# A two-layer graph attention kernel: more constant matmuls ahead of the first weights, two loads swapped on SP, one set of score matmuls divided over two steps

## The chip, the cores and the metric

One core of a Trainium2 chip runs the whole kernel. The metric is device time in microseconds of one execution; several executions are timed and the median is compared. A trace of one profiled execution is read beside them.

## The reference

For each of 64 graphs (128 nodes, 256 features) two graph attention layers, a residual and a layer norm:

```python
def gat_layer(x, mask, W, a_src, a_dst, bias, concat):
    xl = (x @ W).reshape(B, N, H, F)
    asrc = einsum('bnhf,hf->bnh', xl, a_src)
    adst = einsum('bnhf,hf->bnh', xl, a_dst)
    e = leaky_relu(asrc[:, :, None, :] + adst[:, None, :, :], 0.2)
    e = where(mask[..., None], e, -1e9)
    attn = softmax(e, axis=1)
    out = einsum('bsdh,bshf->bdhf', attn, xl)
    ...
mask = (adj > 0) | eye(N)
h = elu(gat_layer(x, mask, W1, att_src1, att_dst1, b1, concat=True))   # 4 heads of 128
h = gat_layer(h, mask, W2, att_src2, att_dst2, b2, concat=False)       # 1 head of 256
return layernorm(x + h)
```

## The kernel before

Each of the five engines runs its own hand-written program, a loop over steps t. In one step every engine works on several graphs at once, each at another stage: TensorE forms product1 (x times W1, 12 matmuls, in high and low parts) of graph t, transposes the mask of graph t-3 and the attention of graph t-6, forms combine1 of t-7, product2 of t-9 and combine2 of t-11. VectorE in step t makes the logits of t-4 (L522), then evicts xl(t) (xl_out, L496), takes the maximum of t-4 (max1, L539), makes the mask of t+2 (make_mask, L513), and so on. The order inside a step is written out by hand in each engine's `step`, so an instruction that waits holds up all that stands behind it on its engine. product1's PSUM tile has no second buffer: product1(t+1) waits until VectorE has evicted xl(t). VectorE's and TensorE's steps start at -4; VectorE makes masks 0 and 1 in steps -2 and -1, ahead of xl_out(0).

Ahead of the loop stands the setup of the weights. ScalarE's queue loads att1, the second half of W1T, the second half of W1 (by rows) and the attention rows of layer 2; SP's loads the first half of W1T, the first half of W1 and xT of the first two graphs, waits for W1T and att1 (L279), then issues adj(0), b1, xT(1), W2, adj(1), xT(2), adj(2), xT(3) and b2, where the number counts pairs of graphs. b1 and b2 are broadcast to all 128 partitions by the load.

TensorE first runs `keep_busy(WARM)` (L772): each call is one float32 matmul of a constant 128x128 tile of ones with itself (L629), whose result is never read. It then waits for W1T, multiplies it with the attention vectors (L778, 16 instructions in the trace), and runs two more calls. VectorE rounds the second half of W1 to its high part when it has arrived (L603), makes the low part (low_w1, L485), and only then copies W1T's products into the score columns of w1_hi (L607) and w1_lo (L609); product1(0) on TensorE waits for L607. ScalarE makes bias1 from b1 (L464), and VectorE's xl_out(0) waits for it.

Layer 2's weights are prepared inside the first steps: TensorE transposes W2 in step 1 (w2_transposes), multiplies it with layer 2's attention vectors in step 2 (layer2_scores, L645, 16 instructions), and forms column sums in step 5 (L622, L623). VectorE copies the scores into w2_hi and w2_lo (L473, L475) in its step 3. In steps 0, 3, 4 and 5 TensorE runs `keep_busy(2)` at the same place.

Of the kernel before, what the change touches and what calls it, by code (L numbers as in the profile page):

```python
# [5 lines left out]
P = 128  # L6
# [13 lines left out]
def after(eng, sem, count):  # L20

    if count > 0:
        eng.wait_ge(sem, count)


def gat_block_program(nc, x, xT, adj, W1, W1T, att1_cols, b1, W2, att2_b2, out):
# [2 lines left out]
    F, H, _ = att1_cols.shape  # L29
    HF = H * F  # L30
    DO = W2.shape[1]
    WARM = 6
    assert N == P and F == P and D % P == 0 and DO == D
    KC = D // P
    assert KC == 2
# [13 lines left out]
    with ctx:  # L49
        def sb(name, shape, dt=F32):  # L50
            return ctx.enter_context(nc.sbuf_tensor(name, shape, dt))
# [4 lines left out]
        def sem(name):  # L56
            return ctx.enter_context(nc.semaphore(name))
# [12 lines left out]
        b1_all = sb("b1_all", [P, HG, HH * F])  # L70
# [73 lines left out]
        b1_in = sem("b1_in")  # L144
# [72 lines left out]
        def live(g):  # L217
            return 0 <= g < B
# [9 lines left out]
        @block.sync  # L228
        def _(sp):
            def load_xT(q):  # L230
                slot = q % (RING // PAIR)
                after(sp, x_lo_done, q * PAIR + PAIR - RING)
                sp.dma_start(xT_sb[:, slot * PAIR:slot * PAIR + PAIR].rearrange("p g c n -> p g (c n)"),
                             xT[q]).then_inc(xT_in[slot], 16)

            def load_adj(q):
                slot = q % (RING // PAIR)
                after(sp, mask_done, q * PAIR + PAIR - RING)
                sp.dma_start(adj_sb[:, slot * PAIR:slot * PAIR + PAIR, :], adj[q]).then_inc(adj_in[slot], 16)

            def load_x(q):
                slot = q % (RING // PAIR)
                after(sp, resid_done, q * PAIR + PAIR - RING)
                sp.dma_start(x_sb[:, slot * PAIR:slot * PAIR + PAIR, :], x[q]).then_inc(x_in[slot], 16)

            def store(q):
                slot = q % 2
                sp.wait_ge(y_done, q * PAIR + PAIR)
                sp.dma_start(out[q], y_sb[:, slot * PAIR:slot * PAIR + PAIR, :]).then_inc(y_out[slot], 16)

            def table_out(g):
                sp.wait_ge(row_done, g + 1)
                sp.dma_start(score_table[g], row_sb[:, g % 3, :]).then_inc(table_in, 16)

            def spread_rows(g):
                sp.wait_ge(table_in, 16 * (g + 1))
                after(sp, logit1_done, g - 2)
                sp.dma_start(rows[:, g % 3].rearrange("p h n -> p (h n)"),
                             score_table[g].rearrange("h n -> (h n)").partition_broadcast(P)).then_inc(rows_in[g % 3], 16)

            def step(t):
                if live(t):
                    table_out(t)
                if t % PAIR == 0 and live(t + 4 * PAIR):
                    load_xT(t // PAIR + 4)
                if t % PAIR == 0 and live(t + 3 * PAIR):
                    load_adj(t // PAIR + 3)
                if t % PAIR == 0 and live(t - 6):
                    load_x((t - 6) // PAIR)
                if live(t):  # L270
                    spread_rows(t)
                if (t - STORE) % PAIR == PAIR - 1 and live(t - STORE):
                    store((t - STORE) // PAIR)

            sp.dma_start(w1T[:, 0:HH].rearrange("p h c k -> p (h c k)"), W1T[:, 0:HH * D]).then_inc(w1T_in, 16)
            sp.dma_start(w1[:, 0].rearrange("p j n -> p (j n)"), W1[0:P]).then_inc(w1_first_in, 16)
            load_xT(0)

            sp.wait_ge(w1T_in, 16 * 3)  # L279
            load_adj(0)  # L280
            sp.dma_start(b1_all[:].rearrange("p j n -> p (j n)"), b1.partition_broadcast(P)).then_inc(b1_in, 16)
            load_xT(1)
            sp.dma_start(w2[:], W2.rearrange("(h p) n -> p h n", p=P)).then_inc(w2_in, 16)
            load_adj(1)
            load_xT(2)
            load_adj(2)
            load_xT(3)
            sp.dma_start(b2_all[:], att2_b2[2 * D:3 * D].partition_broadcast(P)).then_inc(b2_in, 16)
            for t in range(0, STEPS):
                step(t)  # L290
            for s in y_out:
                sp.wait_ge(s, 16 * (PAIRS // 2))
# [176 lines left out]
        def _(dve):  # L469
# [22 lines left out]
            def xl_out(g):  # L492
                dve.wait_ge(xl_made, g + 1)
                if g == 0:
                    dve.wait_ge(bias1_ready, 1)
                nc.vector.tensor_tensor(xl[:, g % LR], ps_xl[:, :, 0:GW], bias1[:], ALU.add).then_inc(xl_done, 1)  # L496
# [19 lines left out]
            def logits1(g):  # L516
                dve.wait_ge(rows_in[g % 3], 16 * (g // 3 + 1))
                dve.wait_ge(mask_turned, g + 1)
                after(dve, lrelu1_done, g - 1)
                for h in range(H):  # L520
                    target = h % HH * HW + F + 1
                    last = nc.vector.scalar_tensor_tensor(logit1[:, g % 2, h], rows[:, g % 3, h], xl[:, g % LR, h // HH, target:target + 1], ps_mask,  # L522
                                                          ALU.add, ALU.add)
                last.then_inc(logit1_done, 1)
# [40 lines left out]
            def step(t):  # L565
                if live(t - 4):
                    logits1(t - 4)
                if live(t):
                    xl_out(t)
                if t == 3:  # L570
                    layer2_scores()
                if t == 6:
                    layer2_bias()
                if live(t - 12):
                    moments_begin(t - 12)
                if live(t - 11):
                    invert2(t - 11)
                if live(t - 12):
                    moments_end(t - 12)
                if live(t - 9):  # L580
                    xl2_out(t - 9)
                if live(t - 4):
                    max1(t - 4)
                if live(t - 15):
                    layer_norm(t - 15)
                if live(t - 5):
                    invert1(t - 5)
                if live(t + 2):
                    make_mask(t + 2)
                if live(t - 10):  # L590
                    max2(t - 10)
                if live(t - 7):
                    elu(t - 7)
                if live(t - 11):
                    residual(t - 11)
                if (t - 12) % PAIR == PAIR - 1 and live(t - 12):
                    variances((t - 12) // PAIR)
# [19 lines left out]
        def _(pe):  # L617
# [22 lines left out]
            def layer2_scores(heads):  # L640
                pe.wait_ge(att2_done, 1)
                pe.wait_ge(w2T_done, KC)
                for h in heads:
                    for c in range(KC):
                        last = nc.tensor.matmul(ps_xl2[:, 2 * h:2 * h + 2], w2T[:, c, h], att2_cols[:, :, c], start=(c == 0), stop=(c == KC - 1))  # L645
                last.then_inc(w2_scores_made, 1)
# [90 lines left out]
            def step(t):  # L737
                if live(t):
                    product1_first(t)
                if live(t - 9):  # L740
                    product2_first(t - 9)
                if live(t):
                    product1_rest(t)
                if t == 1:
                    w2_transposes()
                elif t == 2:
                    layer2_scores(range(0, HH))
                    layer2_scores(range(HH, H))
                elif 0 <= t < 6:
                    keep_busy(2)  # L750
                if t == 5:
                    layer2_column_sums()
                if live(t - 9):
                    product2_rest(t - 9)
                if live(t - 11):
                    prob2_transpose(t - 11)
                if live(t - 10):
                    logits2(t - 10)
                if live(t - 7):
                    combine1(t - 7)  # L760
                if live(t - 3):
                    mask_transpose(t - 3)
                if live(t - 6):
                    attn1_transpose(t - 6)
                if live(t):
                    source_rows(t)
                if live(t - 11):
                    combine2(t - 11)

            pe.wait_ge(consts_ready, 2)  # L770

            keep_busy(WARM)  # L772
            pe.wait_ge(w1T_in, 16 * 3)
# [46 lines left out]
```

## Time and profile before

| | us |
|---|---|
| median of 3 runs | 357.78 |
| lowest, highest | 357.75, 359.04 |
| the profiled execution, its own time | 358.26 |
| its span in the profile | 356.5 |

Engines are named PE (TensorE), PEld (TensorE's weight loads), DVE (VectorE), ACT (ScalarE), POOL (GpSimd) and SP (SyncE); SPq is SP's queue of DMA issues. Times run from the span's start. A float32 matmul appears as two instructions. In the chain that ended last, each piece is what released the next one.

### The profile page before, as it was taken

The numbers are of one execution on the slowest core, as the hardware profiler recorded it, in microseconds if no ns is written. First come the engines' busy times: TensorE is split into PE (matmuls) and PEld (weight loads), VectorE is DVE, ScalarE is ACT, GpSimd is POOL, SyncE is SP. The second block draws the span as 40 slices with busy tenths as digits, with TensorE's granted clock in tenths as the row PEclk, the third lists the DMA queues.
The fourth block names the chain that finished last, engine by engine and source line by source line (L and its number), as shares of the span: only waits on it lengthen the run. The fifth ranks groups of instructions, "written<-read, shape, count | busy, mean of one in ns | idle before, by whom it ended". The sixth has DMA issues, their size and how long they took to land.

```text
span 356.5 us, 9436 instructions
## 1 busy us (share of the span) xinstructions
PE 339.8 (95%) x2769; PEld 328.1 (92%) x2769; DVE 331.3 (93%) x1067; ACT 310.3 (87%) x1096; POOL 300.6 (84%) x623
## 2 busy tenths in 40 slices
PE   6999999999999999999999999999999999988982
PEld 5888999999999999999999999999999999977960
DVE  2579999999999999999999999999999999999884
ACT  2349999999999999999999999999999999999950
POOL 3858999999989999999999999999899977677761
PEclk9999999999999999999999999999999999999995
DMA  6755343444444445544355455544444333341012
GB/s 197 264 162 180 142 141 120 134 132 128 138 128 162 138 134 161 164 146 141 128 138 156 129 149 165 161 129 130 141 155 142 104 114 120 119 150 59 29 62 88
DMA packets 29753, 48.84 MB, mean 137 GB/s; under 512 B 3588, under 2 KB 8584, under 8 KB 29704
## 3 DMA queue, kind: packets, MB, share of 16 engines
q1 hardware_dynamic: 29264, 47.72, 43.0%
q8 instruction: 23, 0.38, 0.4%
q10 hardware_dynamic: 440, 0.53, 0.4%
q14 instruction: 26, 0.21, 0.2%
HBM read 39.72 MB, written 8.52 MB: 135 GB/s over the span
## 4 chain that ended last, share of the span: by engine, by line
PE 85%; ACT 5%; DVE 4%; DMA 2%; issue 2%; DVEq 0%; POOLq 0%; POOL 0%; ACTq 0%; SPq 0%
PE ps_xl L658 24%; PE ps_xl L683 24%; PE ps_u L708 15%; PE ps_l L679 7%; PE ps_zp L652 7%; PE ps_z L722 2%; PE ps_l L715 2%; DVE logit L522 2%; PE ps_z L735 2%; ACT prob L391 2%; DMA b_all<-in_b_dram 1%; DMA w1T<-in_W1T_dram 1%; ACT expu L420 1%; PE ps_zp L727 1%; ACT lrelu L387 1%
## 5 line engine op out<-in xcount | busy, mean ns | idle before, releaser
L315 POOL TENSOR_SCALAR attn<-prob,rden 128x128 f32<-128x128 f32 x256 | 90.4, 372 | 21.2 <-DVE rden L555 21.2
L329 POOL TENSOR_TENSOR hT_lo<-hT,hT_hi 128x256 fp32r<-128x256 f32 x128 | 91.9, 739 | 10.7 <-ACT hT_hi L396 10.7
L391 ACT ACTIVATE prob<-lrelu,negmax 128x128 f32<-128x128 f32 x256 | 98.9, 387 | 0.2 <-DVE negmax L539 0.2
L522 DVE SCALAR_TENSOR_TENSOR logit<-rows,xl,ps_zp 128x128 f32<-128x128 f32 x256 | 71.2, 338 | 0.0
L708 PE MATMUL ps_u<-attn1T,xl 128*128 128x128 f32 x512 | 67.8, 275 | 0.3 <-DVE hT L534 0.3
L708 PEld LDWEIGHTS ps_u<-attn1T,xl 128*128 128x128 f32 x512 | 62.2, 192 | 0.5 <-DVE hT L534 0.5
L420 ACT ACTIVATE expu<-ps_u,minus_one 128x512 f32<-128x512 f32 x64 | 43.9, 686 | 13.3 <-PE ps_u L708 12.4
L658 PE MATMUL ps_xl<-w_hi,xT_hi 128*128 128x260 f32 x256 | 51.9, 325 | 0.9 <-issue 0.9
L303 POOL TENSOR_TENSOR xT_lo<-xT_sb,xT_hi 128x256 fp32r<-128x256 f32 x64 | 47.9, 748 | 5.4
L496 DVE TENSOR_TENSOR xl<-ps_xl,bias 128x520 f32<-128x520 f32 x64 | 44.7, 698 | 7.7 <-PE ps_xl L658 4.7
L391 ACT ACTIVATION_READ_ACCUMULATOR prob<-lrelu,negmax 128x1 f32 x256 | 47.8, 187 | 0.0
L534 DVE SCALAR_TENSOR_TENSOR hT<-expu,ps_u 128x512 f32<-128x512 f32 x64 | 43.5, 680 | 3.2 <-ACT expu L420 2.8
L387 ACT ACTIVATE lrelu<-logit 128x512 f32<-128x512 f32 x64 | 40.5, 633 | 5.2 <-DVE logit L522 2.6
L679 PE MATMUL ps_l<-xl,prob2T 128*128 128x256 f32 x128 | 39.7, 392 | 4.2 <-ACT prob2T L373 4.2
L539 DVE TENSOR_REDUCE negmax<-lrelu 128x4 f32<-128x512 f32 x64 | 43.3, 677 | 0.4
L683 PE MATMUL ps_xl<-w_hi,hT_hi 128*128 128x258 f32 x256 | 43.1, 290 | 0.0
L658 PEld LDWEIGHTS ps_xl<-w_hi,xT_hi 128*128 128x128 f32 x256 | 38.8, 189 | 3.9 <-issue 1.1
L683 PE MATMUL ps_xl<-w_hi,hT_lo 128*128 128x258 f32 x256 | 41.3, 283 | 0.0
L683 PE MATMUL ps_xl<-w_lo,hT_hi 128*128 128x258 f32 x256 | 41.2, 283 | 0.0
L658 PE MATMUL ps_xl<-w_lo,xT_hi 128*128 128x260 f32 x256 | 41.0, 282 | 0.0
L658 PE MATMUL ps_xl<-w_hi,xT_lo 128*128 128x260 f32 x256 | 41.0, 282 | 0.0
L396 ACT CAST hT_hi<-hT 128x512 fp32r<-128x512 f32 x64 | 38.7, 604 | 0.4 <-DVE hT L534 0.4
(81 smaller groups left out, 787.4 us busy)
## 6 DMA issues: line engine op xcount, KB each, us to landing
rows<-score_table SPq DMA_DIRECT2D x64, 256.0 KB, 3.5
xT_sb<-in_xT_dram SPq DMA_DIRECT2D x32, 256.0 KB, 2.8
x_sb<-in_x_dram SPq DMA_DIRECT2D x32, 256.0 KB, 3.5
out_dram<-y_sb SPq DMA_DIRECT2D x32, 256.0 KB, 3.6
adj_sb<-in_adj_dram SPq DMA_DIRECT2D x32, 128.0 KB, 2.7
score_table<-row_sb SPq DMA_DIRECT2D x64, 2.0 KB
w<-in_W_dram SPq DMA_DIRECT2D x1, 512.0 KB, 5.5
w1T<-in_W1T_dram SPq DMA_DIRECT2D x1, 256.0 KB, 3.3
```

What stands on the lines that cost most here:

```text
L303: nc.gpsimd.tensor_tensor(xT_lo[:, g % RING], xT_sb[:, g % RING], xT_hi[:, g % RING].bitcast(F32), ALU.subtract).then_inc(x_lo_done, 1)
L315: last = nc.gpsimd.tensor_scalar(attn1[:, g % 3, h], prob1[:, g % 2, h], rden1[:, g % 3, h:h + 1], 1.0, ALU.mult, ALU.mult)
L329: nc.gpsimd.tensor_tensor(hT_lo[:, g % 2, heads], hT[:, g % 2, heads], hT_hi[:, g % 2, heads].bitcast(F32), ALU.subtract).then_inc(h_lo_do ...
L387: nc.scalar.activation(lrelu1[:, g % 3], logit1[:, g % 2], ACT.Prelu, alpha=NEG_SLOPE).then_inc(lrelu1_done, 1)
L391: return nc.scalar.activation(prob1[:, b, h], lrelu1[:, g % 3, h], ACT.Exp, bias=negmax1[:, b, h:h + 1], accum_out=den1[:, b, h:h + 1])
L420: nc.scalar.activation(expu[:, g % 2], ps_u[:, :, :], ACT.Exp, bias=minus_one[:, 0:1]).then_inc(expu_done, 1)
L496: nc.vector.tensor_tensor(xl[:, g % LR], ps_xl[:, :, 0:GW], bias1[:], ALU.add).then_inc(xl_done, 1)
L522: last = nc.vector.scalar_tensor_tensor(logit1[:, g % 2, h], rows[:, g % 3, h], xl[:, g % LR, h // HH, target:target + 1], ps_mask, ALU.ad ...
L658: last = nc.tensor.matmul(ps_xl[:, j, 0:GW], x_part[:, c, :], w_part[:, c, j, :], start=(first and c == 0), stop=(final and c == KC - 1))
L679: nc.tensor.matmul(ps_u2, prob2T[:, g % 2], xl2[:, g % 3, 0:DO], start=True, stop=True).then_inc(u2_made, 1)
L683: last = nc.tensor.matmul(ps_xl2[:, 0:W2C], h_part[:, h], w_part[:, h, :], start=(first and h == 0), stop=(final and h == H - 1))
L708: last = nc.tensor.matmul(ps_u[:, h, :], xl[:, g % LR, j, hh * HW:hh * HW + F], attn1T[:, g % 2, h], start=True, stop=True)
```

## The change

WARM goes from 6 to 10. SP issues b1 ahead of adj(0). TensorE runs layer 2's score matmuls of the first two heads in step 2 and those of the last two in step 3, where they take the place of two keep_busy calls; VectorE's copies of the scores go from its step 3 to its step 4, where they stand behind xl_out(4) and ahead of max1(0).

```diff
-    WARM = 6
+    WARM = 10
...
             sp.wait_ge(w1T_in, 16 * 3)
+            sp.dma_start(b1_all[:].rearrange("p j n -> p (j n)"), b1.partition_broadcast(P)).then_inc(b1_in, 16)
             load_adj(0)
-            sp.dma_start(b1_all[:].rearrange("p j n -> p (j n)"), b1.partition_broadcast(P)).then_inc(b1_in, 16)
             load_xT(1)
...
                 if live(t):
                     xl_out(t)
-                if t == 3:
+                if t == 4:
                     layer2_scores()
...
                 elif t == 2:
                     layer2_scores(range(0, HH))
+                elif t == 3:
                     layer2_scores(range(HH, H))
                 elif 0 <= t < 6:
                     keep_busy(2)
```

## Rows read from the trace of the kernel before

**Rows 1.** The page: shares of the chain that ended last, by engine.

```profile
PE 85%; ACT 5%; DVE 4%; DMA 2%; issue 2%; DVEq 0%; POOLq 0%; POOL 0%; ACTq 0%; SPq 0%
```

**Rows 2.** Busy time by stretch: stretch, length, busy us (PE, PEld, DVE, ACT, POOL), clock, DMA.

```profile
3.00:4.00 1.00, 1.00 (x6) 0.81 (x4) 0.00 (x0) 1.00 (x1) 0.00 (x0) 1.00 0.97 323
...
100.00:150.00 50.00, 50.00 (x419) 49.14 (x419) 49.58 (x164) 47.19 (x170) 45.80 (x95) 1.00 0.46 142
```

**Rows 3.** The chain that ended last, first 29 us: start, length, what.

```profile
1.22 4.16 DMA w1T<-in_W1T_dram
...
5.77 4.36 DMA b_all<-in_b_dram
...
10.15 0.73 ACT bias L464
...
10.99 0.71 DVE xl L496
...
16.25 1.92 PE ps_xl L645 x16
...
20.66 0.84 DVE mask L513
21.50 1.03 DVE logit L522 x4
...
24.98 0.44 PE ps_l L629 x4
...
28.05 0.04 DVE xl L496
```

**Rows 4.** Timeline up to xl(0) and W2's first use: start, length, engine, what.

```profile
1.18 2.93 PE L629 MATMUL ps_l<-ones 128*128 128x128 f32 x12 [1.18 <-POOL minus_half L354]
...
5.42 2.05 PE L778 MATMUL ps_zp<-att,w1T 128*128 128x128 f32 x16 [1.32 <-DMA w1T<-in_W1T_dram]
5.77 0.48 SPq L281 DMA_DIRECT2D b_all<-in_b_dram  x1
...
7.59 1.10 DVE L485 TENSOR_TENSOR w_lo<-w,w_hi 128x512 fp32r<-128x512 f32 x1
...
8.61 0.16 DVE L607 CAST w_hi<-ps_zp 128x16 fp32r<-128x16 f32 x1
...
8.87 0.72 PE L658 MATMUL ps_xl<-w_hi,xT_hi 128*128 128x260 f32 x4 [0.95 <-issue]
...
9.02 1.15 POOL L303 TENSOR_TENSOR xT_lo<-xT_sb,xT_hi 128x256 fp32r<-128x256 f32 x1
...
9.49 1.03 DVE L513 SCALAR_TENSOR_TENSOR mask<-adj_sb,mask_table 128x128 bf16<-128x128 int32 x2
...
9.91 0.64 PE L658 MATMUL ps_xl<-w_lo,xT_hi 128*128 128x260 f32 x4
...
12.26 1.05 ACT L445 CAST w_hi<-w 128x1024 fp32r<-128x1024 f32 x1
```

**Rows 5.** DMA issues at 5.4 (adj(0)) and 7.25 (adj(1)): KB, us to landing.

```profile
adj_sb<-in_adj_dram SPq DMA_DIRECT2D x1, 128.0 KB, 2.0
...
adj_sb<-in_adj_dram SPq DMA_DIRECT2D x1, 128.0 KB, 5.4
```

**Rows 6.** Line 513, masks 0 and 1: durations in ns, least, median, most.

```profile
L513 DVE SCALAR_TENSOR_TENSOR mask<-adj_sb,mask_table x2: 280/554/828, 9.5 to 10.2; 128x128 bf16<-128x128 int32 x2
```

**Rows 7.** Timeline of steps 3 to 5, VectorE and TensorE.

```profile
19.77 0.70 DVE L496 TENSOR_TENSOR xl<-ps_xl,bias 128x520 f32<-128x520 f32 x1 [2.60 <-PE ps_xl L658]
...
20.39 0.16 DVE L473 CAST w_hi<-ps_xl 128x8 fp32r<-128x8 f32 x1
...
20.52 0.27 PE L722 MATMUL ps_z<-ident,xl 128*4 128x128 f32 x1 [0.29 <-DVE xl L496]
...
22.46 0.69 DVE L496 TENSOR_TENSOR xl<-ps_xl,bias 128x520 f32<-128x520 f32 x1
...
23.23 0.69 DVE L539 TENSOR_REDUCE negmax<-lrelu 128x4 f32<-128x512 f32 x1
```

## The prediction

> **What bounds the kernel now.** I read the page's chain, the busy time by stretch, the chain in order of time, and the timeline with the DMAs, in that order. The page's chain says that TensorE is the bound: it holds 85% of the chain that ended last [rows 1]. The stretch view says where: from 100 to 150 us TensorE has no idle time, and VectorE next to none [rows 2]. The change touches nothing there. All three parts of it lie in the first 29 us, where the chain hops between DMAs, ScalarE, VectorE and TensorE [rows 3]. As all later work hangs on TensorE's order, a start that is shortened by some time should shift the rest by that time and change nothing else. So the question is how much earlier the chain passes through two places: the first eviction of xl, and steps 2 to 6.
>
> In that chain the reader should see: W1T arrives at 5.38, which releases SP; SP issues adj and only then b1; b1 takes 4.36 us; ScalarE makes bias1 from it in 0.73; VectorE evicts xl(0) at 10.99 [rows 3]. Later the 16 score matmuls stand on the chain with 1.92 us, and VectorE's two score copies, a mask, the first logits and xl(4) follow [rows 3].
>
> The profiled execution took 358.26 us, 1.76 over its span of 356.5 and 0.48 over the median of 357.78. The sum below is a difference within that execution; I take it off the median.
>
> **Part 1, four more keep_busy calls: nothing.** A call is two instructions in the trace, as the six calls appear as 12, together 2.93 us, 0.244 each [rows 4]. The extra 8 cost 1.95 us at that rate, or 0.96 at the 0.12 at which W1T's 16 matmuls run right after (2.05 us for 16) [rows 4]. By the durations the first is the lower of the two clocks (1.2 GHz) and the second the higher (2.4); the granted-clock column reads 1.00 already from 3 to 4 us, with 6 instructions in that time [rows 2], so I go by the durations. The burst then ends between 5.07 and 6.06, and W1T's matmuls, which start at 5.42 now, start between no later and 0.64 later. I take the middle, 0.3. What covers it: the score columns are copied at 8.61 behind low_w1, which fills VectorE from 7.59 to 8.69 because W1's second half came only then; W1T's matmuls end at 7.47, two further keep_busy calls (4 instructions of 0.12) by 7.95, and product1(0) starts at 8.87 [rows 4]. With 0.64 more they end at 8.59, still ahead. If that cover were gone, the cost would be the whole 0.64. There is nothing to gain in this execution either: W1T's matmuls already run at the full clock.
>
> **Part 2, b1 ahead of adj(0) on SP: 0.3 us.** Both are issued right after the same wait; the rest of the queue keeps its place. b1 is now issued right behind W1T's arrival, at 5.40 instead of 5.77, and adj at 5.88, behind b1's issue of 0.48 [rows 3, 4]. adj took 2.0 us [rows 5], b1 4.36 behind it [rows 3]. If b1 keeps 4.36, it lands at 9.76 and bias1 is done 0.37 earlier, so xl(0) could start at 10.62. The other limit is TensorE: the last four matmuls of product1(0) start at 9.91 and take 0.64, to 10.55 [rows 4], so no more than 0.44 can be had here at all.
>
> What may take it back is adj. VectorE stands in order: masks 0 and 1 run at 9.49, right behind low_w1, with adj landed long since, and xl(0) is queued behind them [rows 4]. With b1 ahead, adj lands late. The nearest row from below is its own 2.0 (landing at 7.9, no effect), from above adj(1) behind the long W2 load, 5.4 [rows 5], landing at 11.3. Between those I go by the pair: adj and b1 together were through at 10.13, and the same bytes in the other order should be through at about the same time, so adj lands at 10.1. Of the two masks one took 0.28 and the other 0.83 [rows 6]; the first stood beside a subtraction on GpSimd that ran from 9.02 to 10.17, itself slow [rows 4], the second ran after it. Past 10.17 I take 0.28 twice: the masks end near 10.68, and xl(0) starts there, 0.3 before 10.99.
>
> The trace has this order already: adj, issued first, landed first and well ahead of b1. The Trainium skill, "DMA: Bandwidth & Descriptors", section "Queues, rings and completion order", says that a DMA engine takes the descriptors of one ring in ring order. By it adj could not land at 7.9 any more, and masks would become what xl(0) waits for, as I assume; this rule speaks against the swap, but whether it takes back all of it no row decides.
>
> **Part 3, layer 2's score matmuls over steps 2 and 3: 0.75 us.** Eight of 16 matmuls leave step 2: 1.92/2 = 0.96 less there, and source_rows(2) and product1(3) come 0.96 earlier (an eviction takes 0.70, so xl(2), begun when product1(2) ends at 16.25, is out by 16.95, before the first half ends at 17.21, and nothing new is waited for) [rows 3, 7]. product1(3) ends at 18.79 instead of 19.75. In step 3 the two keep_busy calls go, and the other 8 matmuls come in their place. On the chain two calls are worth 0.44 (the same 4 instructions in step 5), so TensorE loses 0.52: the step's end moves forward by 0.44 in its own work. But now VectorE was what TensorE waited for in step 3, not its own queue: it sat until xl(3) at 20.47 [rows 7]. In the new order: product1(3) to 18.79, scores to 19.75, transposes of mask and rows 0.24 (xl(3) is out by 19.51), product1(4) from 20.0 to 21.47. VectorE: xl(3) 18.81 to 19.51, no score copies, mask(5) 0.84 at worst, logits 1.03, done by 21.38. So xl(4) starts at 21.5 instead of 22.46: 0.96 gained. What I could not get is more than that, since TensorE and VectorE arrive within 0.1 of each other.
>
> Then VectorE pays: its two score copies, 0.16 for the first [rows 7] and as much for the second, now stand after xl(4) and ahead of max1(0). xl(4) ends at 22.2, the copies at 22.47 to 22.5, max1(0) starts there instead of at 23.23: 0.75 of the 0.96 is left. Behind max1(0) are queued mask(6), logits1(1) and xl(5) on VectorE, the exponentials of graph 0 on ScalarE and the column sums on TensorE, which need the copies (now done near 22.5, while the keep_busy ahead of the sums begins at 24.98 before the change [rows 3], about 23.9 after it). VectorE has hardly a gap from there to xl(6) at 28.05 [rows 3, 7], so it carries 0.75 on and TensorE, 0.2 ahead of it, waits. W2 is not in the way: ScalarE rounds it from 12.26 [rows 4], so it is there by then, and TensorE comes to it only behind product1(1), 1.44 us of matmuls after xl(0)'s end at 11.70, with 0.44 off not before 12.7. Bounds: 0.4 if VectorE's copies come dearer, as they would beside GpSimd, where a mask went from 0.28 to 0.83; 0.96 if they fall into a wait.
>
> **Sum:** 0 + 0.3 + 0.75 = 1.05 us. 357.78 - 1.05 = 356.7.
>
> **The rivals.**
> (a) Part 3 gives most of it back on VectorE (the copies, and a mask beside GpSimd, now in the tight step 4): 0.4 left of it and 0.1 of part 2, 0.5 in all, 357.3. For it: VectorE's near lack of gaps in steps 4 to 6. Against: the copies are 0.33 in all and were on the chain before as well.
> (b) More: part 2 gives its full 0.44, the copies cost nothing, and mask(5) runs at 0.28 in place of 0.84, which shortens the next steps too: 0.44 + 0.96 + 0.56 = 1.96, 355.8. Against: TensorE's own work then bounds step 3, so little of the 0.56 can show.
> (c) Slower: adj behind b1. It decides as soon as masks 0 and 1 end later than 10.99 + 0.75 = 11.74, that is if adj lands after 11.2 with quick masks or 10.7 with slow ones (1.03 for the two [rows 4]). At adj(1)'s 5.4 us, issued at 5.88, it lands at 11.28, xl(0) starts at 12.3, 1.3 late, and 1.3 - 0.75 = 0.55 is lost: 358.3. For it: adj(1) stands behind b1 and took those 5.4. Against: adj(1) has W2's 512 KB and a part of xT ahead of it too, while only b1's 256 KB would be newly ahead of adj(0).
> (d) Part 1 is not free: the burst ends at 6.06 and the 16 matmuls of W1T run at the half clock, 3.9 us, to 9.96, instead of 2.05. product1(0) then starts 1.1 late, xl(0) near 11.7, and of all gains 0.1 is left: 357.7. Against: they ran at the full clock after a shorter burst and a gap. The Trainium skill, "TensorE: Matmul & The Clock Gate", section "What's actually happening", says that the moment when the clock rises is not tied to the kernel's start and varies from run to run. By it the longer burst would help some executions and hurt none but by its 0.64; the trace holds one execution and shows one rise.
>
> **How the numbers follow.** Forecast (356.3 to 357.1) 0.54; (a) 0.20; (b) 0.14; (c) 0.08; (d) 0.04. About 0.5%, 1.79 us, is what a measurement of this kernel can tell from no change: faster means under 355.99, slower over 359.57. Faster is most of (b), 0.11. Slower is the far end of (c) or (d), 0.03. The rest, 0.86, is within 0.5%, and most of that is on the faster side. The range runs from (b)'s end, 355.8, to just over (d) and short of (c), 357.9: left out are (c), and the tails of the others.
>
> **What would show it.** Right: b1 lands near 9.8 and adj near 10.1, masks 0 and 1 stand at about 10.1 and xl(0) at about 10.7; W1T's matmuls start at 5.4 to 6.1 and product1(0) by 8.9; 8 score matmuls in step 2, 8 in step 3; xl(4) some 1.2 earlier, xl(6) some 1.05 earlier at 27.0, and the same distance at the end. Part 2 is wrong if VectorE waits for adj beyond 10.7; part 3 if xl(6) moved by less than xl(0) plus 0.4; part 1 if product1(0) starts after 8.9. The whole is wrong if the 1.05 is there at 29 us and gone at 100 us: then TensorE was not the bound that the stretch view shows.

## The result, and the profile after

| | us |
|---|---|
| after, median of 6 runs | 356.74 (356.26 to 357.34) |
| before, median of 6 runs, the three shown earlier among them | 358.51 (357.75 to 359.04) |
| ratio, 95% interval | 0.9953 (0.9942 to 0.9963) |
| profiled execution after: own time, span | 356.26, 354.5 |

By the ratio the change makes the kernel 1.7 us faster (1.77 by the medians); 1.05 was forecast. The absolute number came out almost on the forecast of 356.7 only because the median of before rose from 357.78 to 358.51 with more runs.

The chain that ended last, kernel after, first 27 us (start, length, what; compare [rows 3]):

```profile
1.23 4.19 DMA w1T<-in_W1T_dram
...
5.80 0.49 SPq L239
...
6.33 4.19 DMA xT_sb<-in_xT_dram
...
15.63 0.98 PE ps_xl L645 x8
...
18.20 0.79 PE ps_xl L645 x8
...
20.81 0.70 DVE xl L496
21.51 0.09 DVE w_hi L473
...
21.70 0.68 DVE negmax L539
22.38 0.30 DVE mask L513
...
26.48 0.69 DVE xl L496
```

b1 has left the chain. Both halves of the score matmuls stand on it, and the score copies stand between xl(4) and max1. xl(6) comes at 26.48 instead of 28.05: 1.57 earlier.

The timeline up to xl(0), kernel after (compare [rows 4]):

```profile
1.19 4.25 PE L629 MATMUL ps_l<-ones 128*128 128x128 f32 x20 [1.19 <-POOL minus_half L354]
...
5.46 2.05 PE L779 MATMUL ps_zp<-att,w1T 128*128 128x128 f32 x16
...
8.22 0.16 DVE L607 CAST w_hi<-ps_zp 128x16 fp32r<-128x16 f32 x1
...
8.48 0.72 PE L658 MATMUL ps_xl<-w_hi,xT_hi 128*128 128x260 f32 x4 [0.52 <-issue]
...
9.51 0.72 ACT L464 ACTIVATE bias<-b_all,ones 128x512 f32<-128x512 f32 x1 [3.71 <-DMA b_all<-in_b_dram]
...
9.93 0.50 DVE L513 SCALAR_TENSOR_TENSOR mask<-adj_sb,mask_table 128x128 bf16<-128x128 int32 x2 [0.74 <-DMA adj_sb<-in_adj_dram]
...
10.34 0.70 DVE L496 TENSOR_TENSOR xl<-ps_xl,bias 128x520 f32<-128x520 f32 x1
```

The reader should see three things. The burst of 20 instructions (ten keep_busy calls) fills TensorE up to W1T's arrival, with no gap in front of L779. VectorE now waits 0.74 us for adj, and xl(0) follows the masks, not bias1: the wait moved where the prediction had put it. And xl(0) is 0.65 early, not 0.3. The issues of b1 and of adj(0), us to landing, kernel after:

```profile
b_all<-in_b_dram SPq DMA_DIRECT2D x1, 256.0 KB, 4.1
...
adj_sb<-in_adj_dram SPq DMA_DIRECT2D x1, 128.0 KB, 4.1
```

adj went from 2.0 [rows 5] to 4.1 and lands just behind b1. The middle of the run is as before (busy time by stretch, kernel after; compare [rows 2]):

```profile
100.00:150.00 50.00, 50.00 (x419) 49.12 (x418) 49.58 (x164) 47.25 (x169) 45.77 (x95) 1.00 0.46 147
```

At the end the last residual of the chain stands at 346.71, against 348.13 before: 1.42 of the 1.57 arrived. The spans differ by 2.0 because of one more thing, in the drain, the last steps of the loop, where no new graph comes in. The last combine2 on TensorE, kernel before, then kernel after:

```profile
349.46 1.22 PE L679 MATMUL ps_l<-xl,prob2T 128*128 128x256 f32 x2 [0.35 <-ACT prob2T L373]
```

```profile
347.93 0.70 PE L679 MATMUL ps_l<-xl,prob2T 128*128 128x256 f32 x2 [0.35 <-ACT prob2T L373]
```

The same two instructions took 1.22 and 0.70. It is no effect of the change: over the 14 traces of this study the value was 1.22 in six, 0.93 in one and 0.70 in seven, among them 1.22 when the changed kernel was traced again and 0.70 when the kernel before was. It is the clock: over these instructions the profile's granted clock reads 0.50 in the six, 0.68 in the one and 1.00 in the seven, so in the six it fell before them and in the seven behind them. The span ends 8.3 to 8.4 us behind the last residual of the chain in the six and 7.7 to 7.8 in the seven. About 0.6 of the 2.0 between the two spans is thus luck of these two executions.

### The profile page after: what moved, and what is told of

It reads as the page before. It is cut to its first block, busy times and chain, and to the rows that moved or that the text cites. A ratio compares the mean times of both kernels' runs of the same rounds, so it can differ in the third digit from the quotient of the medians.

```text
span 354.5 us, 9444 instructions
## 1 busy us (share of the span) xinstructions
PE 339.9 (96%) x2773; PEld 328.9 (93%) x2773; DVE 330.4 (93%) x1067; ACT 310.5 (88%) x1096; POOL 301.6 (85%) x623
## 4 chain that ended last, share of the span: by engine, by line
PE 85%; ACT 5%; DVE 4%; DMA 2%; issue 2%; POOL 0%; DVEq 0%; POOLq 0%; SPq 0%; ACTq 0%
PE ps_xl L683 24%; PE ps_xl L658 24%; PE ps_u L708 15%; PE ps_l L679 7%; PE ps_zp L652 7%; DVE logit L522 2%; PE ps_l L715 2%; PE ps_z L722 2%; ACT prob L391 2%; PE ps_z L735 2%; DMA xT_sb<-in_xT_dram 1%; DMA w1T<-in_W1T_dram 1%; ACT expu L420 1%; PE ps_zp L727 1%; ACT lrelu L387 1%
## 5 line engine op out<-in xcount | busy, mean ns | idle before, releaser
L329 POOL TENSOR_TENSOR hT_lo<-hT,hT_hi 128x256 fp32r<-128x256 f32 x128 | 92.1, 741 | 10.7 <-ACT hT_hi L396 10.6
```

Source lines behind the costliest of these rows:

```text
L329: nc.gpsimd.tensor_tensor(hT_lo[:, g % 2, heads], hT[:, g % 2, heads], hT_hi[:, g % 2, heads].bitcast(F32), ALU.subtract).then_inc(h_lo_do ...
```

## The experiments

The theory at the start: the swapped loads give 0.65 us at xl(0), the split scores 0.9, the four keep_busy calls nothing. The rivals: the calls are worth something by the clock; the early arrival of W1's second half in the trace of after (rounded at 6.73 instead of 7.02) is chance.

**The parts alone.** Each is the kernel before with one part:

```diff
-    WARM = 6
+    WARM = 10
```

> Only the four more keep_busy calls. Theory: they end at W1T's arrival and cost and give nothing, so product1(0) starts at 8.9 and xl(0) at 11.0 as before, ratio 1.000 within 0.001. Rival: the longer burst is worth something by the clock, in the setup or in some executions; then the ratio is 0.998 or less and W1T's matmuls or product1(0) stand earlier than before.

```diff
+            sp.dma_start(b1_all[:]...)
             load_adj(0)
-            sp.dma_start(b1_all[:]...)
```

> Only b1 ahead of adj(0). Theory: this is where the 0.65 us at xl(0) come from, with about 0.3 of it because W1's second half and xT(0) land earlier when adj's packets no longer run beside their last ones; xl(0) at 10.3 to 10.4, W1's rounding at 6.7, xl(6) 0.6 earlier than before, ratio 0.998. Rival: the earlier landing of W1 is chance; then W1's rounding stands at 7.0, xl(0) at 10.65, ratio 0.999.

```diff
-                if t == 3:
+                if t == 4:
                     layer2_scores()
...
                     layer2_scores(range(0, HH))
+                elif t == 3:
                     layer2_scores(range(HH, H))
```

> Only the score matmuls over steps 2 and 3 and VectorE's copies in step 4. Theory: xl(0) stays at 11.0, xl(4) comes 1.0 earlier (21.5), VectorE gives back 0.1 to 0.2, xl(6) 0.8 to 0.95 earlier than 28.05, ratio 0.9975. Rival (the prediction's a): at most 0.4 is left at xl(6), ratio 0.999.

Measured, as ratios to the kernel before on the same chip: the calls alone 0.9998 (0.9989 to 1.0006), the loads alone 0.9993 (0.9984 to 1.0001), the scores alone 0.9982 (0.9970 to 0.9993). Multiplied that is 0.9973, not 0.9953. The score part does what the theory says: xl(6) stands 16.05 behind xl(0), against 17.06. But its trace showed something that nothing in the trace of before had shown (timeline, scores alone, six calls):

```profile
1.18 2.93 PE L629 MATMUL ps_l<-ones 128*128 128x128 f32 x12 [1.18 <-POOL minus_half L354]
...
5.46 3.67 PE L779 MATMUL ps_zp<-att,w1T 128*128 128x128 f32 x16 [1.35 <-DMA w1T<-in_W1T_dram]
...
9.17 0.17 DVE L607 CAST w_hi<-ps_zp 128x16 fp32r<-128x16 f32 x1 [1.02 <-PE ps_zp L779]
...
11.17 0.70 DVE L496 TENSOR_TENSOR xl<-ps_xl,bias 128x520 f32<-128x520 f32 x1 [0.61 <-PE ps_xl L658]
```

W1T's 16 matmuls took 3.67 us instead of 2.05 [rows 4], at 0.23 each, by the durations the half clock (1.2 GHz). The cover was gone: VectorE waited 1.02 us for them, and xl(0) 0.61 for TensorE. The calls alone gave xl(0) at 11.49, with bias1 the last to come; by that trace they buy nothing while b1 is late. W1's rounding stood at 6.54 here, with the loads in the old order: its early arrival in the trace of after is chance, as the rival had it.

**The copies.** The changed kernel with VectorE's copies back in step 3:

```diff
-                if t == 4:
+                if t == 3:
                     layer2_scores()
```

> The changed kernel with VectorE's two score copies back in step 3. Theory: in the changed kernel VectorE waits 0.51 us for product1(4) ahead of xl(4), so the copies (0.33) fit in there at no cost, xl(4) stays at 20.8 and max1(0) starts at 21.5 to 21.55 instead of 21.70; 0.15 gained at most, ratio to before 0.995 like the changed kernel. Rival: the copies wait for the second half of the scores, push mask(5) and the logits back, and xl(4) comes 0.2 to 0.4 later than 20.81.

Ratio 0.9971 (0.9960 to 0.9982), no better than the change, which was measured beside other executions of the kernel before. In the trace max1(0) starts 0.69 behind xl(4) instead of 0.89, and the logits now end just when xl(4) starts (21.34). Whether that 0.2 reaches xl(6) hangs on mask(6), which VectorE makes behind max1(0). Where mask(6) takes 0.28, in nine traces, xl(6) stands 5.57 to 5.61 behind xl(4), with the copies in either step. In the four traces of ten calls, split scores and copies in step 4, mask(6) takes 0.38 to 0.64, and xl(6) stands 5.67 to 5.92 behind xl(4), which is mask(6) plus 5.28 or 5.29 each time. Here mask(6) took 0.51 and the distance is 5.61, mask(6) plus 5.10. So by these traces the copies in step 4 cost nothing ahead of a quick mask(6) and their 0.2 ahead of a slow one; that they would cost nothing in step 3 rests on this one trace. Why the time is no better is not shown. In this trace mask(2) waited 2.23 us for adj(1), and xl(1) came 3.13 behind xl(0) instead of 2.57. Hence the third experiment of the next group.

**The change again, and with one thing altered.** First the changed kernel itself; then without its four calls (WARM = 6); then with adj(1) ahead of W2 on SP; then with constant matmuls in the drain, where keep_busy takes the tile that it writes as a second argument:

```diff
-    WARM = 10
+    WARM = 6
```

```diff
+            load_adj(1)
             sp.dma_start(w2[:], W2.rearrange("(h p) n -> p h n", p=P)).then_inc(w2_in, 16)
-            load_adj(1)
```

```diff
+                if B + 8 <= t < B + 11:
+                    keep_busy(2, ps_xl[:, 0, 0:P])
                 if live(t - 11):
                     prob2_transpose(t - 11)
...
+                if B + 8 <= t < B + 11:
+                    keep_busy(1, ps_xl[:, 0, 0:P])
                 if live(t - 11):
                     combine2(t - 11)
```

> The changed kernel once more, on the chip of the next three. If the parts add (0.9993 for the loads alone, 0.9982 for the scores alone), the ratio to before is 0.9975; if the three together are worth more than their sum, it is 0.9955 again, as in its first measurement. xl(0) at 10.3 to 10.5 and xl(6) near 26.5 to 27.0.

> The change without its four keep_busy calls. Theory: the calls are worth nothing where the clock has risen before W1T's matmuls, and something where it has not, since with b1 early nothing else hides late score columns. Then the mean is 0.1 to 0.5 us slower than the whole change, and an execution in which W1T's matmuls take 3 us or more has VectorE waiting for them ahead of the score columns, with xl(0) past 10.9. Rival: the calls are worth nothing; ratio equal to the whole change within 0.0007, and product1(0) by 8.5 whatever W1T's matmuls take.

> The change with adj(1) issued ahead of W2. Theory: in the changed kernel mask(2) waits for adj(1) (1.86 us idle) and holds xl(1) 0.2 to 0.55 us; with adj(1) ahead, mask(2) ends before product1(1), xl(1) stands 2.57 behind xl(0) as in the kernel before, and the whole is 0.2 to 0.5 us faster than the change. Rival: W2 then lands 0.3 later and TensorE's transposes of it in step 1 wait; xl(2) is late by as much and nothing is gained.

> The change with constant matmuls into a free PSUM tile in the last three steps, ahead of the transposes and of combine2. Theory: the last combine2 took 1.22 us in the kernel before and 0.70 in the change because the clock had fallen in the one and not in the other; with the gaps filled it takes 0.70 in every trace, and the mean is 0.1 to 0.3 us better than the change. Rival: the constants stand in front of the transposes when these are ready and cost 0.1 to 0.3.

Measured on one chip: the change 0.9948 (0.9936 to 0.9960), so the three together again gain more than the 0.9973 of the parts multiplied; without the calls 0.9968 (0.9953 to 0.9983); adj(1) first 0.9955 (0.9943 to 0.9967); the constants 0.9961 (0.9948 to 0.9974).

Without the calls (timeline; loads swapped, scores split, six calls):

```profile
6.09 3.65 PE L779 MATMUL ps_zp<-att,w1T 128*128 128x128 f32 x16 [1.98 <-DMA w1T<-in_W1T_dram]
...
9.77 0.18 DVE L607 CAST w_hi<-ps_zp 128x16 fp32r<-128x16 f32 x1 [0.84 <-PE ps_zp L779]
9.83 0.72 ACT L464 ACTIVATE bias<-b_all,ones 128x512 f32<-128x512 f32 x1 [3.39 <-DMA b_all<-in_b_dram]
...
11.76 0.70 DVE L496 TENSOR_TENSOR xl<-ps_xl,bias 128x520 f32<-128x520 f32 x1 [0.60 <-PE ps_xl L658]
```

bias1 is done at 10.55 and xl(0) waits for product1(0) until 11.76: b1's early landing is thrown away by TensorE at the half clock.

adj(1) ahead of W2 takes mask(2)'s wait away and xl(1) stands 2.57 behind xl(0), but when the change was traced again that was 2.58 too: mask(2) waited 1.06 us for adj(1) there and was still done before xl(1). Of the nine traces with b1 first and adj(1) behind W2 the wait holds xl(1) back in two, 2.77 in the first trace of the change and 3.13 above, so there was little to win. The constants in the drain do hold the last combine2 at 0.70 in the trace, and all six executions have a mean granted clock of 0.995 or more, but they cost as much: from xl(6) to the last residual it is 320.64 us instead of 320.2. The theory has the clock right and the rival the cost, and nothing is gained.

**Loads and calls, a larger dose, and two more traces.** The kernel before with the loads swapped and WARM = 10; the change with WARM = 14; one more trace of the kernel before; one more of the change with WARM = 6.

> b1 ahead of adj(0) and ten keep_busy calls, score matmuls as before. Theory: the calls keep W1T's matmuls under 2.8 us, so that b1's earlier landing can show: xl(0) by 10.5, xl(6) 17.06 behind it, ratio to before 0.9975, clearly below 0.9993 of the loads alone and 0.9998 of the calls alone. Rival: the two add, ratio 0.999.

> The change with 14 calls in place of 10, the suspected cost doubled. Theory: the burst now ends at 6.2 to 6.8, W1T's matmuls end at 8.3 to 8.9 and VectorE waits for them ahead of the score columns, so product1(0) stands 0.2 to 0.6 later than in the change and the ratio is 0.0005 to 0.0015 worse than the change's 0.995. Rival: the cover reaches further, or the clock rises more surely, and the ratio is the change's or better.

> The kernel before, one more trace. In two of four traces with six calls W1T's 16 matmuls took 2.05 us, in the other two 3.65 and 3.67. Theory: either value can come again, nothing between 2.8 and 3.6 need; where it is 3.6, the score columns wait for TensorE, but xl(0) is late by less than 0.3, as b1 lands at 10.1 to 10.7 anyway.

> The change without its four calls, one more trace. Theory: W1T's matmuls take 2.05 or 3.6 us; with 2.05 xl(0) stands by 10.5, with 3.6 at 10.9 or later, since product1(0) then ends after adj and b1 have landed.

Loads and calls together gave 0.9973 (0.9963 to 0.9984), where their product would be 0.9991, a difference of 0.0018 that the intervals only just leave standing. It is not the drain, whose state the mean granted clock of an execution tells: in all 14 traces the clock column reads 1.00 up to 346 us, and the mean is at most 0.990 where the last combine2 took 1.22 and at least 0.993 where it took 0.70. Among the executions with 0.992 or more, the calls alone are 0.14 us faster than the kernel before beside them, the loads alone 0.10 and both together 1.27 (means of 7, 7 and 9 executions). So the two need one another, with the reserve that both together ran on another chip than each alone. The second trace of the change without its calls had W1T's matmuls at 3.78 and xl(0) at 11.46. The new trace of the kernel before has the half clock too, and xl(0) 0.5 later behind W1T than in the first trace, where under 0.3 was expected (timeline, then busy time by stretch with its columns as in [rows 2]):

```profile
5.80 3.78 PE L778 MATMUL ps_zp<-att,w1T 128*128 128x128 f32 x16 [1.69 <-DMA w1T<-in_W1T_dram]
...
9.38 1.01 PE L629 MATMUL ps_l<-ones 128*128 128x128 f32 x4
...
9.62 0.18 DVE L607 CAST w_hi<-ps_zp 128x16 fp32r<-128x16 f32 x1 [1.12 <-PE ps_zp L778]
...
11.87 0.70 DVE L496 TENSOR_TENSOR xl<-ps_xl,bias 128x520 f32<-128x520 f32 x1 [0.86 <-PE ps_xl L658]
```

```profile
5.80:9.60 3.80, 3.79 (x18) 3.80 (x19) 1.57 (x2) 0.40 (x1) 2.70 (x4) 1.00 0.55 170
```

18 instructions fill 3.79 us, and the clock column still reads 1.00. It is not W1T that is slow: in the two traces with 3.78 the two keep_busy calls behind, on the constant tile, took 1.01 and 1.06 us, where they take 0.61 otherwise. With fourteen calls (timeline):

```profile
1.18 6.24 PE L629 MATMUL ps_l<-ones 128*128 128x128 f32 x28 [1.18 <-POOL minus_half L354]
...
7.26 1.95 PE L779 MATMUL ps_zp<-att,w1T 128*128 128x128 f32 x16
...
9.25 0.18 DVE L607 CAST w_hi<-ps_zp 128x16 fp32r<-128x16 f32 x1 [1.18 <-PE ps_zp L779]
```

The burst overran W1T by about 2 us, the matmuls ran at the full clock but late, and VectorE waited 1.18 us for them: in this trace too many calls cost as much as too few. The time does not decide it: 0.9955 (0.9936 to 0.9974) is not apart from the change, and its seven executions lie in two groups, 356.12 to 356.52 and 357.17 to 357.72, the traced one in the upper. The upper three have a mean granted clock of 0.988 to 0.990, the lower four 0.992 to 0.994, so some 0.6 of the 1.2 us between the groups is the drain. What the lower group's setup looked like, no trace shows.

All 14 traces (xl(0) counted from SP's first issue behind W1T, since W1T itself landed between 5.2 and 6.1; two times in one field are in the order of the traces):

| loads | calls | W1T's 16 matmuls, us | xl(0) behind W1T, us |
|---|---|---|---|
| as before | 6 | 2.05, 3.67, 3.78 | 5.59, 5.74, 6.09 |
| as before | 10 | 2.72 | 6.16 |
| b1 first | 6 | 2.05, 3.65, 3.78 | 4.84, 5.70, 6.20 |
| b1 first | 10 | 2.05, 2.39, 2.00, 2.24, 2.41, 1.95 | 4.91, 5.11, 4.72, 4.93, 4.77, 5.00 |
| b1 first | 14 | 1.95 | 6.00 |

With the old loads xl(0) comes at 5.6 to 6.2, at either clock. The half clock is hidden only in part there, as xl(0) waited 0.61 and 0.86 us for TensorE in the two traces with it; the trace with ten calls is no earlier because b1 landed late in it. With b1 first and six calls, it is 4.84 or 5.7 and more, by the clock. With both it is 4.72 to 5.11 every time, 4.91 in the mean, 1.0 below the 5.90 of the old loads. Whether it is the length of the burst that helps or the missing gap behind it, these runs do not separate.

## Why the prediction was right or wrong

**The bound.** Right. TensorE has no idle time from 100 to 150 us, and the distance from xl(6) to the last residual of the chain is 320.1 to 320.3 us in every trace but that with constants in the drain. A start shortened by some time arrives at the end.

**Part 1, "nothing".** This step failed. It read one execution, in which W1T's matmuls ran at the full clock after six calls, and concluded that there was nothing to gain. With six calls they took 3.65 to 3.78 us in four traces of six; with ten, never over 2.72 in seven. In time the four calls are worth 0.7 us once the loads are swapped, with the scores split (0.9948 against 0.9968) and without (0.9973 against 0.9993), each difference only just clear of its intervals. Rival (d) had the right resource and the wrong sign: the low clock is what the four calls take away. Its sum was short too: between the end of W1T's matmuls and product1(0) it left no time for VectorE's copy, 0.3 to 0.5 us in the four traces at the half clock. What it cites from the Trainium skill, "TensorE: Matmul & The Clock Gate", section "What's actually happening", was the better guide: the moment of the rise does vary from run to run, as the 2.05 to 3.78 us of W1T's matmuls in the traces with six calls show. I had it beside me and priced the four calls at nothing. The cover was misread too: with the old loads it is b1's late landing that hides part of a late product1(0), and part 2 removes just that. Whoever costs an edit at nothing by its cover must see whether another part of the same change takes the cover away.

**Part 2, 0.3 us.** The mechanism was right: masks behind adj, xl(0) behind the masks. With six calls the loads alone gave 0.25 us in time (0.9993); with ten, about 1.0 by the table, and 0.9 in time (0.9973 against 0.9998 of the calls alone). Two terms were mis-sized. The pair of loads, taken to be through at the same time in either order, that is 4.73 behind W1T, was through 4.1 to 4.7 behind it in the traces with ten calls. And the kernel before was counted by its one trace, 5.59, where four traces of the old order average 5.90. The rule that the prediction cites from the Trainium skill, "DMA: Bandwidth & Descriptors", section "Queues, rings and completion order", agrees with every trace: adj issued behind b1 landed 3.7 us or more after its issue and later than b1, where it had taken 1.9 to 2.0 in front of it. It did speak against the swap and took back only what was reckoned, the masks.

**Part 3, 0.75 us.** The first half was right: xl(4) stands 10.46 to 10.48 behind xl(0) in the traces of the scores alone and of the change, 11.47 before, so 1.0 against 0.96. The second was mis-sized: it took the copies as a fixed 0.2. With the scores alone they cost nothing at xl(6) (5.59 from xl(4) to xl(6) as before, 16.05 instead of 17.06 from xl(0)). They cost, together with rival (a)'s other piece, a slow mask(6), only when the start is early (timeline: the scores alone, then the change traced again):

```profile
23.12 0.28 DVE L513 SCALAR_TENSOR_TENSOR mask<-adj_sb,mask_table 128x128 bf16<-128x128 int32 x1
```

```profile
21.97 0.50 DVE L513 SCALAR_TENSOR_TENSOR mask<-adj_sb,mask_table 128x128 bf16<-128x128 int32 x1
```

With the scores split it took 0.38 to 0.64 in the traces with xl(0) before 10.5, and there xl(6) stands 16.14 to 16.46 behind xl(0). With an early start and the scores whole it is 16.94 and 17.06 (two traces). So part 3 is worth 0.5 to 0.9 where part 2 has worked and 1.0 where it has not. That GpSimd beside it stretches this mask was argued from [rows 6] and not tried by itself.

**The rivals.** (b) came nearest in size, 1.96, by another way: neither the copies nor mask(5) made it, but the loads with the calls. mask(5) did take 0.28 in both traces of the change, but VectorE then waited 0.51 us for TensorE ahead of xl(4), which is what (b) had against it. (c) did not come: VectorE had adj at 9.93 and 9.36 in the two traces of the change, before the 10.7 from which it decides. **The sum:** 1.0 from loads and calls and 0.8 from the scores (0.9950, the mean of the change's two ratios, against 0.9973) make the 1.7 to 1.9 measured (0.9953, 0.9948), against 0.3, 0 and 0.75. That the scores come out so near 0.75 is luck in part, as more was gained at xl(4) than the copies alone took back.

## What to carry to other kernels

Parts of one change at the same place are not costed one by one: what hides one part's cost may be what another part removes, and here two parts that are each worth about nothing are worth 1 us together. One profiled execution shows one outcome of a thing that varies, such as when TensorE's clock rises or when a DMA lands; before an edit that steadies it is priced at nothing, look at more than one trace. The product of the single parts' ratios, set against the ratio of the whole, finds such a pair for a few runs.

## What the runs showed of the hardware

After a burst of 2.93 us and an idle time of 1.2 to 2.0 us, TensorE began W1T's matmuls at the full clock in two traces (idle 1.32 and 1.18) and at the half clock in four (1.35, 1.98, 1.69, 1.17). The length of the gap does not tell which. The profile's clock column read 1.00 in both cases; only the spacing of the instructions, 0.12 or 0.23 us, showed it. At the end of the run the column does show it: the last combine2 takes 0.70 us where the column reads 1.00 over it and 1.22 where it reads 0.50.
